# A decoder layer with turned sum, gates and routed output product in halves, kept-row norm on GpSimd and new orders

**Profile.** One profiled execution on the slowest core, in us unless ns is written; L12 is line 12 of the kernel. 1 busy time (PEld: TensorE's weight loads), 2 busy tenths in 40 slices (PEclk: granted clock), 3 DMA queues, 4 the chain that ended last, 5 costly groups with the idle time before them and its releaser, 6 DMA issues.

```text
span 177.2 us, 4013 instructions; the slowest of 8 cores (173.9 to 177.2 us)
## 1 busy us (share of the span) xinstructions
PE 163.1 (92%) x1280; PEld 128.1 (72%) x1280; DVE 133.9 (76%) x421; ACT 103.7 (58%) x301; POOL 69.6 (39%) x120
## 2 busy tenths in 40 slices
PE   7859999999999999999999999998999887999870
PEld 2549887899889787999878898885685543566540
DVE  0389999989589848577768896399889686926783
ACT  3333609996579268649678776343638563786200
POOL 3056555899916313347942566010152100000303
PEclk9996999999999699999999999999999999999996
DMA  4896447727984000330310005826051896000011
GB/s 139 183 344 224 122 117 244 209 83 156 275 273 108 0 0 6 86 93 0 79 43 0 6 0 97 201 39 143 5 122 13 157 184 129 2 5 0 17 48 59
DMA packets 12949, 17.77 MB, mean 100 GB/s; under 512 B 1088, under 2 KB 8064, under 8 KB 12928
## 3 DMA queue, kind: packets, MB, share of 16 engines
q1 hardware_dynamic: 12928, 17.51, 39.0%
HBM read 8.56 MB, written 0.52 MB: 51 GB/s over the span
## 4 chain that ended last, share of the span: by engine, by line
PE 74%; DMA 9%; DVE 7%; SPq 5%; ACT 2%; issue 2%; POOL 1%; POOLq 0%; DVEq 0%; ACTq 0%
PE bank L684 13%; PE bank L640 7%; PE bank L694 7%; PE y_bank L745 7%; PE bank L717 6%; PE bank L729 5%; DMA h_rows<-in_w_qkv 4%; PE bank L706 4%; PE bank L704 3%; PE bank L900 3%; SPq L443 3%; DMA fk_parts<-wqkv_low 2%; PE bank L834 2%; PE bank L886 2%; PE bank L731 2%; DMA wqkv_high<-m_row 2%
## 5 line engine op out<-in xcount | busy, mean ns | idle before, releaser
L564 POOL TENSOR_SCALAR probs<-probs,row_inv 128x128 f32<-128x128 f32 x64 | 27.4, 448 | 20.4 <-DVE row_inv L1290 20.2
L993 ACT ACTIVATE probs<-scores,neg_max 128x128 f32<-128x128 f32 x64 | 28.5, 452 | 6.7 <-DVE neg_max L1281 4.9
L556 POOL TENSOR_TENSOR qk_rot<-qk_rot,rope_sin 128x512 f32<-128x512 f32 x16 | 23.9, 1503 | 11.4 <-DVE rope_sin L1269 11.3
L1281 DVE CUSTOM_DVE_ANT_0 scores<-bank,mask_s 128x128 f32<-128x128 f32 x64 | 19.4, 352 | 4.8 <-ACT probs L993 4.2
L1299 DVE TENSOR_REDUCE m_max<-bank 128x2 f32<-128x512 f32 x32 | 20.1, 681 | 3.3 <-PE bank L868 3.3
L1119 ACT ACTIVATE m_probs<-bank 128x512 f32<-128x512 f32 x32 | 17.0, 603 | 3.5 <-PE bank L886 2.1
L684 PE MATMUL bank<-x_t_high,wqkv_high 128*128 128x256 f32 x64 | 14.6, 311 | 2.3 <-DVE wqkv_low L1208 1.8
L1005 ACT ACTIVATE probs_t<-bank 128x384 f32<-128x384 f32 x32 | 13.8, 485 | 1.7 <-PE bank L717 1.6
L655 PE MATMUL y_bank<-warm_tile 128*128 128x512 bf16 x44 | 13.9, 448 | 1.0 <-POOL warm_tile L533 1.0
L684 PEld LDWEIGHTS bank<-x_t_high,wqkv_high 128*128 128x128 f32 x64 | 10.7, 203 | 4.5 <-DVE wqkv_low L1208 3.4
L717 PE MATMUL bank<-ident,probs 128*128 128x128 f32 x96 | 13.5, 276 | 0.0
(11 more groups left out here) (232 smaller groups left out, 409.3 us busy)
## 6 DMA issues: line engine op xcount, KB each, us to landing
...
```

The source lines that it names most:

```text
L556: nc.gpsimd.tensor_tensor(tile, tile, both(rope_sin[n % 2]), ALU.add).then_inc(rot_done, 1)
L564: ins = nc.gpsimd.tensor_scalar(tile, tile, row_inv[:, n % STAT_SLOTS, t:t + 1], 1.0, ALU.mult, ALU.mult)
L993: ins = nc.scalar.activation(probs[:, n % P_SLOTS, lo:hi], scores[:, n % S_SLOTS, lo:hi], ACT.Exp, bias=neg_max[:, at, t:t + 1], scale=-1. ...
L1281: ins = nc.vector.tensor_tensor_reduce(out=scores[:, n % S_SLOTS, lo:hi], in0=ring.bank("scores", b, h)[:, lo:hi], in1=mask_s[:, (1 - t) * ...
```

**Starting point.**

| | before |
|---|---|
| time, median of 3 | 179.76 us (179.73 to 180.09) |
| profiled execution, time | 179.0 us |
| its span, slowest core | 177.2 us (cores: 173.9 to 177.2) |
| TensorE (PE) busy | 163.1 us, 92% |
| VectorE (DVE) busy | 133.9 us, 76% |
| ScalarE (ACT) busy | 103.7 us, 58% |
| GpSimd (POOL) busy | 69.6 us, 39% |
| chain that ended last | PE 74%, DMA 9%, DVE 7%, SPq 5%, ACT 2%, issue 2% |

**Reference program.**

```python
x = _layernorm(x + _L0_attn_ref(x, L0_attn_W_qkv, L0_attn_W_out), axis=-1)
x = _layernorm(x + _L0_xattn_ref(x, ctx_1024, ctx_1024, ...), axis=-1)
x = _layernorm(x + _L0_ffn_ref(x, ...), axis=-1)
# _L0_ffn_ref, heads H = 16, hd = 16:
q_scaled = (q_norm + query_embedding[None]) * jax.nn.softplus(temperature)[None]
attn = jax.nn.softmax(jnp.einsum('bhqd,bhkd->bhqk', q_scaled, k) / math.sqrt(hd), axis=-1)
h = jnp.einsum('bhqk,bhkd->bhqd', attn, v)
h = h.transpose(0, 2, 1, 3).reshape(Bsz, Nn, C)
gates = jax.nn.softmax(h @ Wr.T + br, axis=-1)
...
out = h * masked_gates.sum(axis=-1, keepdims=True)
return out @ Wp.T + bp
```

**Patch.**

- `hT` turns h in two halves of 128 columns; heads are stored in the order of their quads, and the rows of the output and gate weights are permuted in host memory to match. Gate logits and output product accumulate half by half.
- The bias of the routed values is added when h is copied out of PSUM (`hT`), so the values themselves are only scaled; ScalarE writes them from PSUM straight into `v_wide`. VectorE's `fv` and GpSimd's `v_copy` are gone.
- `norm2` (the kept rows x2) moves from VectorE to GpSimd; the variance's addition of epsilon moves from GpSimd to VectorE, for all three norms.
- 8 exponential slots in place of 4, four of them in the tile `v1`.
- New orders of the steps on all five engines. The count of warm steps stays at 22.

```diff
-MP_SLOTS = 4
+MP_TILE, MP_SLOTS = 4, 8
 ORDER = {
     "tensor": """
...
-        m_again:1:3 m_turn:1:3 m_again:1:4 m_back:1:0 hT:0:0 m_values:1:1 m_again:1:5 gate_logits:0:0 m_again:1:6
-        m_back:1:1 m_values:1:2 m_again:1:7 ffn:0:0 m_values:1:3 m_back:1:2 warm_again:0:21 m_back:1:3 hT:1:0 warm:0:9
-        warm:0:10 gate_logits:1:0 warm:0:11 warm_again:0:23 ffn:1:0 warm_again:0:19
...
+        m_again:1:3 m_back:0:3 m_again:1:4 m_again:1:5 gate_logits:0:0 hT:0:1 m_values:1:1 gate_logits:0:1 m_back:1:0
+        m_again:1:6 m_again:1:7 m_back:1:1 ffn:0:0 ffn:0:1 m_values:1:2 m_values:1:3 m_back:1:2 m_back:1:3 warm:0:9
+        hT:1:0 hT:1:1 gate_logits:1:0 gate_logits:1:1 ffn:1:0 warm_again:0:19 ffn:1:1 warm_again:0:21 warm:0:10
+        warm_again:0:23 warm:0:11
     "vector": """
...
-        m_back:1:1 factor:0:0 sum3:0:0 m_back:1:2 m_back:1:3 sum3:0:1 norm3:0:0 norm3:0:1 gate:1:0 factor:1:0 sum3:1:0
-        sum3:1:1 norm3:1:0 norm3:1:1
...
+        m_back:1:2 m_back:1:3 sum3:0:1 norm3:0:0 gate:1:0 norm3:0:1 factor:1:0 sum3:1:0 sum3:1:1 norm3:1:0 norm3:1:1
     "gpsimd": """
...
-        z1:0:0 unit:1:10 clear:1:0 unit:1:11 norm:1:2 norm:1:3 norm:1:4 z2:0:0 norm:1:5 norm:1:6 bias3:0:0 again_k:0:0
-        again_q:0:0 norm:1:7 v_copy:0:0 z1:1:0 z2:1:0 bias3:1:0 clear:1:1 again_k:1:0 again_q:1:0 v_copy:1:0 sum3:0:0
...
+        z1:0:0 norm:1:2 unit:1:10 unit:1:11 norm:1:3 norm:1:4 z2:0:0 norm:1:5 norm2:0:0 clear:1:0 norm:1:6 again_k:0:0
+        again_q:0:0 norm:1:7 z1:1:0 z2:1:0 clear:1:1 norm2:1:0 again_k:1:0 bias3:0:0 again_q:1:0 sum3:0:0 bias3:1:0
         sum3:0:1 sum3:1:0 sum3:1:1
     "sync": """
...
-        m_turn:0:1 stack_q:0:3 load:0:4 stack_k:1:0 m_turn:0:2 stack_q:1:0 stack_k:1:1 stack_q:1:1 m_turn:0:3
-        stack_q:1:2 stack_k:1:2 stack_q:1:3 stack_k:1:3 m_turn:1:0 m_turn:1:1 m_turn:1:2 m_turn:1:3 norm3:0:0 norm3:0:1
...
+        m_turn:0:0 m_turn:0:1 stack_k:0:3 stack_q:0:3 m_turn:0:2 stack_k:1:0 stack_q:1:0 stack_k:1:1 m_turn:0:3
+        stack_q:1:1 stack_q:1:2 stack_k:1:2 stack_k:1:3 stack_q:1:3 m_turn:1:0 m_turn:1:1 m_turn:1:2 m_turn:1:3
+        norm3:0:0 norm3:0:1 norm3:1:0 norm3:1:1
...
+        def prob_slot(n):
+
+            s = n % MP_SLOTS
+            if s < MP_TILE:
+                return m_probs[:, s, :]
+            at = (s - MP_TILE) % 2 * BANK
+            return v1[:, (s - MP_TILE) // 2, at:at + BANK]
...
                 def inverse_std(n, b):
-                    pool.wait_ge(moments_done[n], b + 1)
-                    nc.gpsimd.tensor_scalar(var_eps[:, n, :], moments[:, n, :, 1], EPS, None, ALU.add)\
-                        .then_inc(var_done[n], 1)
                     pool.wait_ge(var_done[n], b + 1)
...
+                    elif name == "norm2":
...
+                        pool.wait_ge(moments_done[1], b + 1)
+                        pool.wait_ge(rstd_done[1], b + 1)
+                        for t in range(T):
+                            ins = nc.gpsimd.tensor_scalar(x2_kept[:, b % X2_SLOTS, t, :], z[:, 1, t, :], moments[:, 1, t, 0:1],
+                                                          rstd[:, 1, t:t + 1], ALU.subtract, ALU.mult)
+                        ins.then_inc(layer_done[1], 1)
...
-                    elif name == "v_copy":
-
-                        pool.wait_ge(v_wide_cleared, b + 1)
-                        pool.wait_ge(fv_done, b + 1)
-                        nc.gpsimd.tensor_copy(v_wide[b][:, :, :, 0:D3], by_head(fv)).then_inc(v_wide_done, 1)
...
-                        pe.wait_ge(h_rows_done, (b + 1) * QUADS)
-                        transposed(step, h_rows)
...
+                        pe.wait_ge(h_rows_done, b * QUADS + (i + 1) * (QUADS // KC))
                         bank = ring.take(pe, *step)
                         for t in range(T):
+                            ins = nc.tensor.transpose(bank[:, t * P:(t + 1) * P], h_rows[:, t, i * P:(i + 1) * P], ident[:, :])
                         ins.then_inc(ring.filled(*step), 1)
...
+                    elif name in ("gate_logits", "ffn"):
...
+                        pe.wait_ge(h_t_done, b * KC + i + 1)
+                        if i == 0:
+                            ring.take(pe, name, b, 0)
+                        bank = ring.bank(name, b, 0)
+                        width, at = (NG, C) if name == "gate_logits" else (C, 0)
+                        for t in range(T):
+                            ins = nc.tensor.matmul(bank[:, t * width:(t + 1) * width], h_t[:, i, t * P:(t + 1) * P],
+                                                   wp_gate[:, i, at:at + width], start=(i == 0 and t == 0),
+                                                   stop=(i == KC - 1), skip_group_check=True)
+                        if i == KC - 1:
+                            ins.then_inc(ring.filled(name, b, 0), 1)
...
+                    elif name == "fv":
+
+                        act.wait_ge(rstd_done[1], b + 1)
+                        act.wait_ge(v_wide_cleared, b + 1)
+                        act.wait_ge(*ring.is_ready(*step))
+                        for t in range(T):
+                            ins = nc.scalar.activation(
+                                v_wide[b][:, t, :, 0:D3], both(ring.bank(*step))[:, t, :].rearrange("p (h d) -> p h d", d=D3),
+                                ACT.Identity, scale=rstd[:, 1, t:t + 1])
+                        ins.then_inc(v_wide_done, 1)
...
-                        copy(h_t[:, :, :], step, h_t_done)
+                        act.wait_ge(*ring.is_ready(*step))
+                        nc.scalar.activation(h_t[:, i, :], ring.bank(*step)[:, 0:N], ACT.Identity,
+                                             bias=column["fbv"][:, i:i + 1]).then_inc(h_t_done, 1)
```

More of the change, by code:

```diff
@@ L84 @@
     "tensor": """
[L85 to L94, removed]
@@ L105 @@
-        warm:0:10 gate_logits:1:0 warm:0:11 warm_again:0:23 ffn:1:0 warm_again:0:19
+        warm:0:6 warm:0:2 warm:0:7 warm:0:1 warm:0:0 unit:0:0 warm:0:8 unit:0:1 unit:0:2 warm:0:3 unit:0:3 warm:0:4
+        warm:0:5 unit:0:4 unit:0:5 unit:0:6 scores:0:0 scores:0:1 unit:0:7 unit:0:10 unit:0:8 scores:0:2 scores:0:3
+        turn:0:0 unit:0:9 unit:0:11 turn:0:1 scores:0:4 scores:0:5 unit:1:0 unit:1:1 turn:0:2 unit:1:2 values:0:0
+        values:0:1 scores:0:6 turn:0:3 unit:1:3 y:0:0 unit:1:6 turn:0:4 y:0:1 values:0:2 values:0:3 scores:0:7 turn:0:5
@@ new lines @@
+        unit:1:7 unit:1:4 unit:1:5 y:0:2 y:0:3 unit:1:10 values:0:4 values:0:5 turn:0:6 fold_bias:0:0 turn:0:7
+        scores:1:0 scores:1:1 scores:1:2 scores:1:3 values:0:6 values:0:7 y:0:4 fold:0:0 y:0:5 turn:1:0 y:0:6 y:0:7
+        g:0:0 x1T:0:0 brow:0:0 unit:1:8 turn:1:1 cross_scores:0:0 unit:1:9 unit:1:11 xv:0:0 cross_turn:0:0 x1T:0:1
+        scores:1:4 values:1:0 values:1:1 turn:1:2 cross_scores:0:1 cross_values:0:0 y:1:0 scores:1:5 scores:1:6
+        cross_turn:0:1 turn:1:3 x2T:0:0 cross_values:0:1 y:1:1 turn:1:4 x2T:0:1 values:1:2 values:1:3 scores:1:7 fq:0:0
@@ new lines @@
+        turn:1:5 fk:0:0 fv:0:0 y:1:2 fkT:0:0 y:1:3 fqT:0:0 xv:1:0 values:1:4 values:1:5 turn:1:6 turn:1:7 y:1:4 y:1:5
+        values:1:6 values:1:7 m_scores:0:0 m_scores:0:1 y:1:6 y:1:7 g:1:0 m_turn:0:0 m_scores:0:2 x1T:1:0 x1T:1:1
+        brow:1:0 cross_scores:1:0 cross_scores:1:1 m_scores:0:3 warm_again:0:4 cross_turn:1:0 m_scores:0:4 m_again:0:0
+        m_turn:0:1 cross_turn:1:1 cross_values:1:0 cross_values:1:1 m_scores:0:5 m_again:0:1 x2T:1:0 warm_again:0:2
+        x2T:1:1 warm_again:0:9 fq:1:0 fk:1:0 m_values:0:0 m_again:0:2 m_turn:0:2 fkT:1:0 m_scores:0:6 warm_again:0:14
@@ new lines @@
+        fqT:1:0 warm_again:0:7 warm_again:0:11 m_again:0:3 m_scores:0:7 fv:1:0 m_back:0:0 m_turn:0:3 m_again:0:4
+        m_values:0:1 m_again:0:5 m_scores:1:0 m_scores:1:1 m_again:0:6 m_back:0:1 m_values:0:2 m_scores:1:2 m_again:0:7
+        m_turn:1:0 m_scores:1:3 warm_again:0:16 m_scores:1:4 m_values:0:3 m_turn:1:1 m_scores:1:5 m_again:1:0
+        m_scores:1:6 m_again:1:1 hT:0:0 m_turn:1:2 m_scores:1:7 m_again:1:2 m_values:1:0 m_back:0:2 m_turn:1:3
+        m_again:1:3 m_back:0:3 m_again:1:4 m_again:1:5 gate_logits:0:0 hT:0:1 m_values:1:1 gate_logits:0:1 m_back:1:0
@@ L110 @@
[L110 to L119, removed]
@@ L120 @@
-        newton:1:0 scaled:1:0 fkT:1:0 m_max:0:6 fqT:1:0 m_max:0:7 fv:1:0 m_back:0:0 m_max:1:0 m_max:1:1 m_max:1:2
-        m_back:0:1 m_max:1:3 m_max:1:4 m_max:1:5 m_max:1:6 m_max:1:7 m_back:0:2 m_back:0:3 m_back:1:0 gate:0:0
-        m_back:1:1 factor:0:0 sum3:0:0 m_back:1:2 m_back:1:3 sum3:0:1 norm3:0:0 norm3:0:1 gate:1:0 factor:1:0 sum3:1:0
-        sum3:1:1 norm3:1:0 norm3:1:1
+        split:0:0 xT:0:0 split:0:1 unit:0:0 split:0:2 unit:0:1 split:0:3 unit:0:2 split:0:4 unit:0:3 split:0:5 split:0:6
@@ new lines @@
+        split:0:7 unit:0:6 split:0:8 mask:0:0 unit:0:7 mask:0:1 norm:0:0 unit:0:10 mask:0:2 split:0:9 norm:0:1 mask:0:3
+        soft:0:0 norm:0:2 unit:0:11 xT:1:0 mask:0:4 norm:0:3 unit:1:0 mask:0:5 unit:1:1 unit:1:2 split_out:0:0
```

(108 more changed lines are left out.)

63 lines of the change are left out of this document (19 added, 44 removed).

**Estimate beforehand.** The prediction took TensorE as fully busy between 80 and 100 us, its work up to about 130 us only reordered, and gains only later: 179.76 - 1.0 (tail) - 0.8 (routed stage) = 178.0 us, between 176.5 and 179.6 us.

**Outcome.** The kernel now needs 1.0% less time.

The changed kernel takes 177.95 us (median of 4 runs, 177.44 to 178.74) against 179.83 us before (median of 4, 179.73 to 180.09): the ratio is 0.9897, with a 95% interval of 0.9857 to 0.9937. It is faster by 1.0%, or 1.88 us.

A forecast was written before the change was run, and what follows sets the result against it.

The forecast's parts named there:

- the reordering before 130 us: TensorE's products up to about 130 us: only reordered, none goes away; counted as nothing in either direction.
- the transfer of batch 0's last row maxima: Routed stage, 140 to 150 us: transfer stands one stacking transfer further forward; with eight slots, 0.8 of 1.3 us counted.
- The slots: Routed stage: with eight exponential slots ScalarE no longer waits for the product reading them; part of the 0.8 us.
- The kept-row norm on GpSimd: Norm behind a clear on GpSimd: ends about when the squares began before; counted as nothing.
- The tail: Second batch's end, with turn, copy and logits in halves and variance sum on VectorE: about 0.9 to 1.0 us gained.
- first half of turn and logits: Tail: first half fits ahead of the last routed output; about 0.3 us less turn and 0.5 less logits after it.
- the norm behind the gate: Tail: norm3 of the last half moves behind the gate on VectorE and puts back some 0.15 us ahead of the factor.
- The variance sum on VectorE: Very end: sum leaves GpSimd (0.30 us), some 0.2 us less on the last chain; first half's sum takes 0.1 back.

**Why the prediction held, and where its steps were off.**

The forecast was 178.0 us; the kernel takes 177.95 us against 179.83 (ratio 0.9897, interval 0.9857 to 0.9937). The number is right, but its larger cause was not in the sum, and three of its terms had other sizes or reasons. That it agrees so closely is in part luck.

**The main cause is the new order of the steps in the last routed stretch of batch 1, which the eight exponential slots permit.** From the last routed exponential of batch 0 to the last routed output, the median core takes 17.34 us, where it took 18.99 before. These 1.65 us are nearly all of the 1.74 us by which the time behind batch 1's second norm statistics got shorter. With this stretch alone in its old order it takes 18.73 us, and the kernel's ratio to before is 0.9986 (0.9954 to 1.0018). With all orders of before and everything else changed the ratio is 1.0021. With the new orders and four slots it is 1.0308: ScalarE waits 4.62 us for tiles that are still to be read by a product which now stands behind the output product of batch 0, and the clock falls as well. Of the 1.39 us that the old order of the stretch costs, about 0.9 us are waits of TensorE (for a row-maximum transfer of batch 1, and twice for an exponential), and 0.43 us are a warm product that stood ahead of the last turn back.

**Nothing from the reordering before 130 us: held.** The median core reaches the end of batch 1's second norm statistics 0.53 us earlier, which is less than kernels alike up to there differ by (124.35 to 125.46 us).

**0.8 us from the transfer of batch 0's last row maxima, one place further forward in SyncE's queue, and from eight slots: the reason was wrong.** The transfer of 3.32 us that this was read from is the first of batch 1; for batch 0's last row maxima TensorE waited only 0.27 us in the kernel before (0.42 us in the changed one), so there was next to nothing to gain. From batch 1's second norm statistics to the last routed exponential of batch 0 the changed kernel takes 20.10 us, where it took 19.58: a loss of 0.52 us in place of a gain. The earlier transfer only repays what the other new orders cost there: with SyncE's old order alone TensorE waits 1.69 us for it, the stage is 1.16 us longer, and 0.65 us are left at the end. That this is near 0.8 us is luck. The slots were counted as the removal of ScalarE's wait. With all orders of before and eight slots these waits are gone (0.49 and 0.85 us), but the last routed stretch is only 0.33 us shorter, and the kernel is no faster. The slots' worth is the order that they allow. The gain of the order in the last stretch, 1.39 us, is the term that was missing.

**The kept-row norm on GpSimd, counted at nothing: wrong.** It takes 2.44 us there and 0.73 us on VectorE, and the step that overwrites its input waits for it. The norm ends 4.6 us behind the norm statistics, while the squares began at 3.6 us before. The end of the squares is 5.29 us behind the norm statistics, where it was 4.26. By the last routed exponential of batch 0 the norm costs 0.43 us. At the end 0.36 us are left in the traces; the measured times (ratio 0.9840 with the norm on VectorE, 0.9783 to 0.9898) do not settle that size. A second cost in the same place was not counted either: VectorE now computes the keys behind the sum of the squares, and TensorE waits 1.03 us to turn them, where it did not wait before. With the norm back on VectorE, 0.61 us of this wait remain.

**The tail, 0.9 to 1.0 us: 0.65 us.** From the last routed output to the gate it is 1.80 us instead of 2.58, a gain of 0.78. I had the first half of turn and logits run ahead of the last routed output. In the new order they stand right behind it, and gain only what they overlap with VectorE's last rows. The halves with the old orders give 0.20 us of it. The 0.15 us that the norm behind the gate was to put back did not appear: gate to sum takes 2.82 us before and after, as the norm fits where VectorE waits for ScalarE's exponential. The variance sum on VectorE, counted as a gain of 0.1 us, came with a loss of 0.13 us: from the first sum to the end it is 6.03 us instead of 5.90. It saves GpSimd's 0.30 us for 0.15, but on the last chain the first half's variance sum now stands ahead of the second half, and GpSimd's power that follows took 0.70 us where it had taken 0.57.

**What the sum left out.** The median core ends 2.55 us earlier (173.40 against 175.95 us), and the measured time, set by the slowest core, fell by 1.88. The cores of the changed kernel end further apart: by 4.7 to 6.1 us in its four executions, where the kernel before shows 0.6 to 3.9 us. With all orders of before the spread is 1.7 to 4.4 us, and with only the last stretch in its old order 2.8 to 5.9, so the new orders are the likely source, but which of them and how was not tried. In the profiled execution the slowest core had a transfer of 6.08 us on its chain and a fall of the clock at 115.4 us that the others did not have. So the total agreed partly by chance: an uncounted gain of the order was set off by uncounted losses (the norm, the late keys, the slowest core).
